# A fused mixer, FFN and mixture-of-experts layer on eight cores: places and order of loads and sums at two stage borders

## The diff under test

In the last sums: the results of steps 76 and 77 are copied to two halves of a place of `ypL` and scattered from there; the last eight gates have their own tile `GTL`, and are turned (into bank 3) right behind the eight before them; `shared_out` uses three pairs of banks in turn; the sum with x1 is written into x1's place `xoL` and stored from there, so that the place of the summed rows is free at `out_ready`; SP issues load i+5 right behind store i, and residual i+3 behind that, after a wait for the landing of store i-2. At the border after the FFN: the loads of turned rows 2 and 3 are issued ahead of pages 11 and 12, and loads 5 and 6 ahead of the wait for x1 and of pages 13 to 15.

```diff
+        yevL = [ypL[3][:, 0], ypL[3][:, 1]]
+        GTL = Region(nc, page_at[7] + 4 * KB).take("GTL", [E + 1, 8 * P], BF16)
...
+        def out_buf(i):
+            return yp[i % NYP][:, 0] if i < NTILE else xoL[(i - NTILE) % NYL][:]
+        def result(n):
+            return yev[n % 2][:] if n < NJ - 2 else yevL[n % 2]
+        def gates(i):
+            return GTL if i >= NT - 8 else GT
...
         def sum_pair(i):
-            return pp[3] if i < NTILE or i % 2 == 0 else pp[2]
+            return pp[3] if i < NTILE else pp[(3, 2, 0)[(i - NTILE) % 3]]
...
             w.wait_ge(down_acc, 32 * NB)
+            load_xs(2)
             load_page(11)
+            load_xs(3)
             load_page(12)
-            for k in (2, 3, 4):
+            for k in (4, 5, 6):
                 load_xs(k)
             x1_landed(w)
             w.wait_ge(xn_ready, NT)
             w.wait_ge(x1_ready, NT)
             for i in range(13, 16):
                 load_page(i)
-            for k in (5, 6):
-                load_xs(k)
...
             def load_sum(i):
                 s, t = i // NTILE, i % NTILE
-                if NYP <= i < NTILE or i >= NTILE + NYL:
-                    k = i - (NYP if s == 0 else NYL)
+                if NYP <= i < NTILE:
+                    k = i - NYP
                     w.wait_ge(y_stored[k % NYL], 16 * (k // NYL + 1))
+                elif i >= NTILE + NYL:
+                    w.wait_ge(out_ready, i - NYL + 1)
...
                 elif i - NTILE >= NYL:
-                    w.wait_ge(out_ready, i - NYL + 1)
+                    k = i - NYL
+                    w.wait_ge(y_stored[k % NYL], 16 * (k // NYL + 1))
                 sp.dma_start(out=res_buf(i)[:], in_=rows(y_out, i)).then_inc(xo_in[i % NYL], 16)
             def store_out(i):
                 w.wait_ge(out_ready, i + 1)
-                sp.dma_start(out=rows(y_out, i), in_=sum_buf(i)[:, 0]).then_inc(y_stored[i % NYL], 16)
+                sp.dma_start(out=rows(y_out, i), in_=out_buf(i)).then_inc(y_stored[i % NYL], 16)
...
             for i in range(NTILE, NT):
                 store_out(i)
-                if i - 1 >= NTILE and i - 1 + NYL < NT:
-                    load_residual(i - 1 + NYL)
-                    load_sum(i - 1 + NYL)
+                if i + NYL < NT:
+                    load_sum(i + NYL)
+                if i - 2 >= NTILE and i - 2 + NYL < NT:
+                    load_residual(i - 2 + NYL)
...
-                    in_=yev[n % 2][:], in_offset=None, bounds_check=top_row, oob_is_err=False
+                    in_=result(n), in_offset=None, bounds_check=top_row, oob_is_err=False
...
# turn_gates(s, h)
+                if s and h:
+                    w.wait_ge(hgT_ready, NJ)
                 for t in range(8):
-                    i = pe.transpose(bank(2).bitcast(BF16)[0:E + 1, t * P:(t + 1) * P], GF[s][:, 8 * h + t, :], eye_b[:])
+                    i = pe.transpose(bank(2 + s * h).bitcast(BF16)[0:E + 1, t * P:(t + 1) * P], GF[s][:, 8 * h + t, :], eye_b[:])
...
# shared_out(i)
-                if i > NTILE + 1:
-                    w.wait_ge(sum1_ready, 2 * (i - 1))
+                if i > NTILE + 2:
+                    w.wait_ge(sum1_ready, 2 * (i - 2))
+                elif i == NTILE + 2:
+                    w.wait_ge(gelu_ready, NJ)
+                    w.wait_ge(xgT_ready, NJ)
...
-                    pe.matmul(half(pt, hh), GT[:, t * P:(t + 1) * P], half(b2s, hh), start=True, stop=False)
+                    pe.matmul(half(pt, hh), gates(i)[:, t * P:(t + 1) * P], half(b2s, hh), start=True, stop=False)
...
-            for b in range(NF, NB):
-                if b % 2 == 0:
-                    turn_gates(1, (b - NF) // 2)
-                for tt in range(TPF):
-                    shared_out(b * TPF + tt)
+            turn_gates(1, 0)
+            turn_gates(1, 1)
+            for i in range(NTILE, NT):
+                shared_out(i)
...
-                    v.tensor_add(y1, y1, res_buf(i)[:]).then_inc(out_ready, 1)
+                    v.tensor_add(out_buf(i), y1, res_buf(i)[:]).then_inc(out_ready, 1)
...
# take_gates(q, h)
+                if q and h:
+                    w.wait_ge(h_acc, NJ)
+                    s.copy(GTL[:], bank(3).bitcast(BF16)[0:E + 1, :]).then_inc(gt_ready, 1)
+                    return
...
# take_y(n)
-                if n >= 2:
+                if n >= NJ - 2:
+                    w.wait_ge(h_acc, NJ)
+                elif n >= 2:
                     w.wait_ge(y_st[n % 2], 16 * (n // 2))
...
-                    s.copy(half(yev[n % 2], hh), half(pp[2], hh)).then_inc(y_copied, 1)
+                    s.copy(half(result(n), hh), half(pp[2], hh)).then_inc(y_copied, 1)
```

More of the change, by code:

```diff
@@ L1598, in scalar_program @@
             take_y(NJ - 1)
[L1599 to L1603, removed]
+            take_gates(1, 0)
+            take_gates(1, 1)
+            for i in range(NTILE, NT):
+                applied(i)
         with nc.Block() as block:
```

## What the kernel has to compute

```python
x1 = x + layernorm(attn(layernorm(x)))
xn = layernorm(x1)
scores = sigmoid(xn @ gate_W); two best of 8 experts, weights g1, g2 (they sum to 1)
expert_out = sum over the two: g * (gelu(xn @ W1[e] + b1[e]) @ W2[e] + b2[e])
shared = gelu(xn @ Ws1 + bs1) @ Ws2 + bs2
y = x1 + layernorm(expert_out + shared)
```

## Baseline

| what | us |
|---|---|
| median of 3 runs | 2664.58 (2661.63 to 2665.7) |
| the profiled execution | 2659.12 |
| span of its slowest core, 6 | 2657.6 |
| spans of the 8 cores | 2639.3 to 2657.6 |
| TensorE busy in the span | 2480.3 (93%) |
| VectorE busy | 1107.7 (42%) |
| ScalarE busy | 749.8 (28%) |
| GpSimd busy | 439.2 (17%) |

### Its profile

How to read it: one execution, slowest core, us unless ns; L and a number is a source line. 1 busy time by engine, 2 the same in 40 slices (tenths; PEclk the granted TensorE clock), 3 DMA queues, 4 the chain that set the end, 5 groups by cost and what they waited for, 6 DMA issues and landing times.

```text
span 2657.6 us, 36648 instructions; the slowest of 8 cores (2639.3 to 2657.6 us)
## 1 busy us (share of the span) xinstructions
PE 2480.3 (93%) x12410; PEld 1153.2 (43%) x12650; DVE 1107.7 (42%) x1825; ACT 749.8 (28%) x1182; POOL 439.2 (17%) x704
## 2 busy tenths in 40 slices
PE   3999999999999999999999999999999799998964
PEld 1444444444444444444444444444444355544411
DVE  4576656676221513314124242441423142154557
ACT  2545545554210110201102011020111344444421
POOL 1011111100100100101102011010111144444422
PEclk9999999999999999999999999999999899999975
DMA  9597867513774796896988988885676545679887
GB/s 186 92 134 135 144 133 127 109 69 112 199 196 158 221 247 198 243 225 204 233 222 239 206 237 227 237 277 190 244 267 224 175 150 163 188 247 286 271 267 268
DMA packets 186114, 528.35 MB, mean 199 GB/s; under 512 B 50375, under 2 KB 94023, under 8 KB 157264
## 3 DMA queue, kind: packets, MB, share of 16 engines
q1 hardware_dynamic: 99328, 355.09, 42.4%
q0 software_dynamic: 85312, 168.69, 30.8%
q10 hardware_dynamic: 1296, 2.20, 0.2%
HBM read 463.38 MB, written 161.48 MB: 235 GB/s over the span
## 4 chain that ended last, share of the span: by engine, by line
PE 80%; DMA 6%; issue 6%; DVE 4%; ACT 1%; POOL 1%; SPq 1%; DVEq 0%; another core or an unknown queue 0%; POOLq 0%; ACTq 0%
PE pp L894 32%; PE pp L915 17%; PE pp L837 8%; PE pp L795 7%; PE pp L999 4%; PE pp L1023 3%; PE pp L806 3%; DMA y<-yp 1%; PE pp L743 1%; DMA scr_y<-yev,DST 1%; PE pp L972 1%; PE pp L981 1%; SPq L416 1%; DMA xo<-y 1%; PE pp L814 1%
## 5 line engine op out<-in xcount | busy, mean ns | idle before, releaser
L894 PE MATMUL pp<-h2Tin,ring 128*128 128x512 bf16 x4014 | 883.4, 380 | 10.6 <-DVE h2Tin L1203 3.7
L894 PEld LDWEIGHTS pp<-h2Tin,ring 128*128 128x128 bf16 x4096 | 400.0, 98 | 490.3 <-issue 9.9
L1525 ACT ACTIVATE slu<-pp 128x512 f32<-128x512 f32 x256 | 152.8, 597 | 1037.6 <-PE pp L894 1037.6
L915 PE MATMUL pp<-ring,gT 128*128 128x512 bf16 x2001 | 439.8, 379 | 2.6
L1336 DVE TENSOR_TENSOR gT<-slu,pp 128x512 bf16<-128x512 f32 x256 | 176.0, 687 | 555.1 <-PE pp L894 552.0
L915 PEld LDWEIGHTS pp<-ring,gT 128*128 128x128 bf16 x2048 | 199.4, 98 | 240.2
L1350 DVE TENSOR_TENSOR zb<-zb,pp 128x512 f32<-128x512 f32 x64 | 44.0, 687 | 374.4 <-PE pp L915 374.4
L1023 PE MATMUL pp<-page,hgT 128*128 x617 | 148.9, 383 | 11.0 <-ACT yev L1562 10.6
L659 POOL TENSOR_SCALAR rz<-mvz 128x1 f32<-128x1 f32 x32 | 7.1, 221 | 909.9 <-DVE mvz L1178 909.9
L999 PE MATMUL pp<-page,xgT 128*128 x618 | 151.1, 387 | 2.2 <-issue 0.6
L795 PE MATMUL pp<-hT,WdV 128*128 128x512 bf16 x502 | 121.1, 381 | 3.1 <-ACT hT L1437 2.6
(11 more groups left out here) (199 smaller groups left out, 2475.7 us busy)
## 6 DMA issues: line engine op xcount, KB each, us to landing
ring<-scr_w SPq DMA_DIRECT2D x192, 1024.0 KB, 8.5
xr<-x SPq DMA_DIRECT2D x32, 512.0 KB, 8.7
scr_mix<-xr SPq DMA_DIRECT2D x32, 512.0 KB, 2.8
zb<-scr_mix POOLq DMA_DIRECT2D x32, 512.0 KB, 12.0
xb<-x POOLq DMA_DIRECT2D x32, 512.0 KB, 9.2
scr_e<-W POOLq DMA_DIRECT2D x16, 1024.0 KB, 60.0
y<-zb POOLq DMA_DIRECT2D x32, 512.0 KB, 6.6
page<-scr_e SPq DMA_DIRECT2D x16, 1024.0 KB, 7.9
```

What stands on the lines that cost most here:

```text
L894: i = pe.matmul(bank(2 * (fc % 2) + kind), wv[:, kc, (fc % 4) * P:(fc % 4 + 1) * P], src[:, kc, :], start=(kc == 0), stop=(kc == DC - 1))
L915: i = pe.matmul(bank(4 + tt), gT[:, 8 * q + fc, tt * P:(tt + 1) * P], wv[:, fc, :], start=(q == 0 and fc == 0), stop=(q == 3 and fc == 7))
L1525: s.activation(slu[fc % 2][:], bank(2 * (fc % 2)), AF.Silu).then_inc(silu_ready, 1)
```

## Expected

Core 6 sets the time, with TensorE waiting for turned rows in stretch A and VectorE for loads and TensorE in stretch B. Savings of 16.3 + 9.3 = 25.6 us take the median from 2664.58 to 2639 us, range 2629 to 2651.

## Measured

The edit saved 0.69% of the run time.

The changed kernel is faster: ratio to the kernel before 0.9931, 95% interval [0.9911, 0.9951], which is 18.4 us (13 to 24) of 2663. The forecast was 25.6 us, 0.9904. The plain median of its six runs, 2668 us, says nothing, because three of them were in a slower state that any kernel can meet, with one die at a lower clock; the ratio leaves those out. The profiled execution took 2644.85 us.

A forecast was written before the change was run, and what follows sets the result against it.

The forecast's parts named there:

- stretch A: Shared expert's first product, about 2035 to 2117 us: reordered loads cut waits for turned rows, saving 16.3 us.
- the wait at tile 24: Last sums: VectorE's wait for TensorE, late by 6.59 us plus a second wait; its absence would show the forecast right.
- the engines' total work: Stretch A: 33.7 us of queued transfers from 2043.3 let load 5 land at about 2077, starting block 5 then, not 2090.35.
- My check of the chain against the total: Stretch A: loads waiting for blocks, at 6.6 us each, put load 5 at 2071 to 2073; the later transfer bound was taken.
- The clock: Stretch A: block 5 returns to full clock, 6.85 us instead of 9.79, saving 2.9 us.
- Rival 1: Stretch A stays bound by transfers and gives only 9 us: 2646 us; chance 0.09.
- Rival 3: Stretch A: queue order does nothing for load 2; block 2 still starts at 2055.20; under 1 us above forecast, 2640; chance 0.05.
- Stretch B: Last sums, from about 2530 us: earlier start, no gate or load waits, less a transfer charge, saving 9.3 us.
- The charge of 2.5 us: Last sums: cost for transfers at 6.47 us a tile against VectorE's 5.66, a 9 us deficit less 7 absorbed, rounded up.
- the lead: Before the last sums: own places for last results make the scatter and first loads earlier, taken as 1.5 us.
- Rival 2: Last sums stay bound by transfers at 6.47 us a tile and give 2.9 us: 2645 us; chance 0.07.
- rival 4: Last sums: SP's queue blocks itself if stores take over 11.3 us to land; slower, 2679 at 19 us; chance 0.03.
- 5: Both stretches' gains vanish behind something no row shows: 2660 to 2668 us; chance 0.04.

The follow-up runs named there:

- Experiment 10: Changed kernel with pages 11 and 12 back ahead of load 2, loads 5 and 6 still ahead of pages 13 to 15: 0.9909 of the kernel before, stretch A 69.0 us.
- experiment 3: Changed kernel with pages 11 and 12 moved behind all loads of turned rows: 0.9924 of the kernel before, stretch A 66.4 us.
- experiments 5: Changed kernel with four places for turned rows, a semaphore per ScalarE store, and a fourth block that overwrites no stored rows: stretch A 60.5 us, no ratio.
- 9: Changed kernel with four row places, a semaphore per ScalarE store, new block order, and residual i+3 ahead of load i+5: 0.9904 of the kernel before, 2626.45 us profiled.
- experiment 6: Changed kernel with SP's queue and places of the last sums as before, keeping early gates and three bank pairs: 0.9936 of the kernel before, sums 98.8 us.
- experiment 4: Changed kernel with four places for turned rows, loads 2 and 3 waiting for no block: 0.9920 of the kernel before, stretch A 65.1 us.

## Looking back

### Why the prediction was right in sum and wrong in a part

**Sum.** Faster, inside the range, but 7 us short of the forecast. The shortfall is all in stretch A. By the prediction's own signs stretch A failed: on core 6 block 2 waits 4.28 us and not under 3, and blocks 2 to 5 wait 10.25 us together, not some 6, which is just over the 10 us named as wrong (9.7 in the mean). The loads did all go out ahead of page 13, the wait at tile 24 is gone, and the DMA share is 0.93 in the last 80 us of work on the sums (2550 to 2630).

**Stretch A: the step that failed** is the landing time of a load. I took 6.6 us "on a fairly empty queue" from the start of the last sums, and then let the engines' total work, 33.7 us from 2043.3, decide. On core 6 loads 2 and 4 needed 11.05 and 12.96 us (load 2 from 9.0 to 11.7 over the cores), and with two places they are a chain: load 4 waits for block 2, which waits for load 2. That chain (11.05 + 8.75 + 12.96 us from 2044.6) put the start of block 4, not of block 5, at 2077.4. Sums of work bound it only from below. My check of the chain against the total had the right links; it went wrong on the landing times, and by 1.9 us on block 2's clock.

**The same step, second term.** "Page 11, partly moved before 2043 today, now comes afterwards: some 2 us." Both pages left the one place where the engines had room, beside block 0 (share 0.77 to 0.45). Experiment 10 prices that at 3.4 us (2.6 by the wider mean) and experiment 3, which moves the pages out of the way, at 6.0 us (5.1).

**The clock.** I put block 5 "at full clock", 2.9 us. The waits had only become shorter, and the clock still fell: on core 6 block 2 started at 0.61 after its wait of 4.28 us and block 4 at 0.50 after 3.46 us, while block 3, after 2.51 us, ran at 1.00. Without its waits A took 63.3 us before and 62.7 changed, where 58.8 is possible (experiments 5 and 9). Of 4.5 us at the lower clock 0.6 came back.

**Rival 1** (A bound by transfers, 9 us) was the nearer number, at 0.09: A gave 7.2. (Its own working, 6.7 + 2.9, is 9.6.) It was not the cause as it stands: experiments 3 and 10 move the same bytes in another order and are shorter. **Rival 3**, that the order does nothing for load 2, is half true: block 2's wait fell only from 5.8 to 3.9 us. It was wrong about the price, since the order costs blocks 3 to 5.

**Stretch B.** VectorE's 8.5 us for TensorE and 1.6 us for loads went away whole, as written. The charge of 2.5 us for full engines was 1.9 in this execution and 1.1 in the mean of the seven kernels. It lay on residuals, not on loads: I had costed the new place of residual i+3, behind load i+5, at nothing. So the agreement of 9.4 with 9.3 us is partly luck: a smaller charge, for another reason, made up for the lead. The lead gave 0.9 us, and by the wider comparison 0.6, for the 1.5 taken. The last scatter did go out 1.5 us sooner after the last product (1.4 us where it was 2.9, in the mean), but the first load, which waits for it to land, only 0.7 us (8.6 where it was 9.3); why the landing takes up the rest is open. Rival 2, 6.47 us a tile, did not come: 16.8 us from the issue of a load to its use (the load for tile 21, core 6) carried it, and experiment 6 shows the waits where that lead is missing. By the rule of the Trainium skill ("HBM Reference", Specifications), about 358 GB/s for each core of a pair with both streaming, a tile would have needed 5.9 us, an estimate from that page; the windows with full engines show 324 GB/s in the kernel before and 343 above, so the trace lies under it. At 330 GB/s (2575 to 2597 in the changed kernel, share 1.00) the 2.1 MB of a tile take 6.4 us, more than VectorE's 5.66: it held its pace because loads were ahead, and the first transfers to come late were the residuals of tiles 26 to 29.

**Rivals 4 and 5.** No store held SP's queue up: on every core each residual behind a load went out within 0.5 us of the end of that load's issue. The margin was thin, though: rival 4 needed landings of more than 11.3 us, and stores landed after 7.0 to 9.0 us in the median of a core, the slowest after 13.4. The expert steps took 409 to 413 us in all twelve kernels without following the changes, so nothing shows that a part was given back; what moves them by 4 us is open.

### What to carry to other kernels

When transfers are put in another order, look at what ran beside them in the old place: a load that needs nothing belongs in the stretch where the engines have room, and one that waits for a buffer must not stand in front of it. With two buffers a stretch costs the chain of landings at their loaded length, so take that length from loads issued under the same traffic, never from an empty queue. Where the best order still left waits for rows (5.4 us in experiment 3), two more places left none (experiment 4). When one stall goes, read what was late behind it: here loads stood behind the gates, residuals behind the loads, and stores behind one counted semaphore.

### What the runs showed of the hardware

A transfer placed right behind another in the same queue did not slow the first here: load 2 led to a wait of 3.9 us with page 11 behind it and 4.2 us without. With pages 11 and 12 ahead of it the wait was 5.7 us. Loads 2 and 4, 1 MB each, took 11 and 13 us to their use in stretch A on core 6, where one at the start of the last sums took 6.6. The traffic of the other queues is the likely reason, not a shown one, as no run took it away: SP's own queue had 44.2% of the engines' time while load 2 was on its way, POOL's 33.5% and ScalarE's 10.7%.

A small store can be the late one: in experiment 4 ScalarE's first store of 0.5 MB took 10 to 13 us to land beside SP's loads, over the eight cores.
